# Two-layer cross-attention, 32 batches on one core: first masks spread by a product, opening fills and projections regrouped, last third one-hots on VectorE

## What was changed

First masks: two rows of group 0's and of group 1's mask are loaded by ScalarE's queue; VectorE turns them into keep rows (in keepb) and mask rows (in idxb, which is not yet in use), TensorE spreads each keep row over the partitions by a product with ones, and ScalarE copies it to keepb. The masks of all batches are computed later on GpSimd and stored to DRAM at step -4. Fills: GpSimd fills half of kst[0], VectorE the zeros of vpad. Order: group 1's projections move from steps -12, -11 to -10, -9; group 0's v and second-layer k and v from step -9 to steps -2, -1 and 1, with their copies, residuals and the constant c0. Some stack copies and loads change queue or place. Even maxima from j = 4 are turned in ps_prep instead of ps_l, with the waits that follow. The third one-hots of K, M and L go from GpSimd to VectorE, and the squares of x1 of K from GpSimd and VectorE to ScalarE.

```diff
     def prep_slot(g):
-        return (-16, -12)[g] if g < 2 else 8 * g - 16
+        return (-16, -10)[g] if g < 2 else 8 * g - 16
...
         def max_row_bank(j):
-            return ps_l if j < NP - 1 else ps_a
+            if j == NP - 1:
+                return ps_a
+            return ps_l if j % 2 or j < 4 else ps_prep
...
+        def first_rows(tensors, g):
+            return tensors[g][32 * g:32 * g + 2, :]
... (SyncE)
-            sp.dma_start(mask_ld[:, :], mask).then_inc(mask_in, 16)
+            sp.dma_start(wqk[:, :, :], w_qk).then_inc(wqk_in, 16)
             load_x(0)
-            sp.dma_start(wqk[:, :, :], w_qk).then_inc(wqk_in, 16)
             load_c(0)
-            sp.dma_start(mask0[:, :], flat_of(mask, 0).to_broadcast([P, GT])).then_inc(keep0_in, 16)
-            sp.dma_start(wrest[:, :, :], w_rest).then_inc(wrest_in, 16)
             load_x(1)
             load_c(1)
-            sp.wait_ge(masks_ok, 1)
-            sp.dma_start(mrow_scr, mrow32[:, :]).then_inc(mrow_wr, 16)
-            sp.dma_start(keep_scr, keep32[:, :]).then_inc(keep_wr, 16)
... (GpSimd)
+            pool.wait_ge(rows01_ok, 2)
+            pool.memset(kst[0][:, T // 2:, :], 1.0).then_inc(stack0_ok, 1)
             pool.memset(qst[1][:, :, :], 0.0).then_inc(stack_ok, 1)
             pool.memset(kst[1][:, :, :], 1.0).then_inc(stack_ok, 1)
+            pool.memset(qst[2][:, :, :], 0.0).then_inc(stack_ok, 1)
+            pool.memset(kst[2][:, :, :], 1.0).then_inc(stack_ok, 1)
...
-                if u == 7 and is_group(G - 1):
+                if u == 7 and is_group(G - 1) and G - 1 < K:
...
-            third_onehot(M)
...
-            third_onehot(L)
... (TensorE)
+                if i == 0:
+                    pe.wait_ge(keep01_ok, 2)
...
+            def keep_columns(g, bank):
+                nc.tensor.matmul(bank[:, :], ones[32 * g:32 * g + 1, 0:P], first_rows(keepb, g)[0:1, :], start=True, stop=True).then_inc(keep_ps, 1)
...
-                if n == -9:
-                    project_v(0, -1)
-                    project_kv(0, 0)
-                    project_kv(0, 1)
-                    pe.wait_ge(bv_ok, 1)
-                    nc.tensor.matmul(ps_tok[:, 0:P], bv_rep[:, :], woT, start=True, stop=True).then_inc(c0_ps, 1)
+                if n == FIRST:
+                    pe.wait_ge(ones_ok, 1)
+                    pe.wait_ge(rows01_ok, 1)
+                    keep_columns(0, ps_s)
+                    pe.wait_ge(wqk_in, 16)
...
+                if n == -2:
+                    project_v(0, -1)
+                if n == -1:
+                    project_kv(0, 0)
+                if n == 1:
+                    project_kv(0, 1)
+                    pe.wait_ge(bv_ok, 1)
+                    nc.tensor.matmul(ps_tok[:, 0:P], bv_rep[:, :], woT, start=True, stop=True).then_inc(c0_ps, 1)
... (ScalarE)
+                    if at == 0 and g < 2:
+                        act.wait_ge(keep_ps, g + 1)
+                        act.activation(keepb[g][:, :], (ps_s, ps_l)[g][:, :], ACT.Copy).then_inc(keep01_ok, 1)
... (VectorE)
-            nc.vector.memset(kst[0][:, :, :], 1.0).then_inc(stack0_ok, 1)
-            dve.wait_ge(mask_in, 16)
-            nc.vector.tensor_scalar(keep32[:, :], mask_ld[:, :], 0.0, None, ALU.not_equal)
-            nc.vector.tensor_scalar(mrow32[:, :], mask_ld[:, :], 0.0, MASKED / SCALE, ALU.is_equal, ALU.mult).then_inc(masks_ok, 1)
-            dve.wait_ge(keep0_in, 16)
-            nc.vector.tensor_scalar(keepb[0][:, :], mask0[:, :], 0.0, None, ALU.not_equal).then_inc(keep0_ok, 1)
+            dve.wait_ge(mask01_in, 32)
+            for g in range(2):
+                nc.vector.tensor_scalar(first_rows(keepb, g), first_rows((mask01, mask01), g), 0.0, None, ALU.not_equal)
+                nc.vector.tensor_scalar(first_rows(idxb, g), first_rows((mask01, mask01), g), 0.0, MASKED / SCALE,
+                                        ALU.is_equal, ALU.mult).then_inc(rows01_ok, 1)
+            nc.vector.memset(kst[0][:, 0:T // 2, :], 1.0).then_inc(stack0_ok, 1)
...
+                    if G - 1 == K:
+                        onehots(K, 2)
```

More of the change, by code:

```diff
@@ L84, in xattn_kernel @@
         rows_bc = sb("rows_bc", [P, 3, P])
-        ones = sb("ones", [2, GT], BF16)
+        ones = sb("ones", [34, GT], BF16)
         bv_rep = sb("bv_rep", [P, P])
@@ L93, in xattn_kernel @@
         mask_ld = sb("mask_ld", [B, S], I32)
-        mask0 = sb("mask0", [P, GT], I32)
+        mask01 = sb("mask01", [34, GT], I32)
         idx_ld = sb("idx_ld", [B, S], I32)
@@ L178, in xattn_kernel @@
         keep_wr, mrow_wr, idx_wr = sem("keep_wr"), sem("mrow_wr"), sem("idx_wr")
-        ones_ok, setup_ok, vpad_ok, stack0_ok, stack_ok, keep0_in, keep0_ok = [sem(n) for n in (
-            "ones_ok", "setup_ok", "vpad_ok", "stack0_ok", "stack_ok", "keep0_in", "keep0_ok")]
+        ones_ok, setup_ok, vzero_ok, vpad_ok, stack0_ok, stack_ok, keep_ps = [sem(n) for n in (
+            "ones_ok", "setup_ok", "vzero_ok", "vpad_ok", "stack0_ok", "stack_ok", "keep_ps")]
         ones_in = sems("ones_in", 3)
+        mask01_in, rows01_ok, keep01_ok = sem("mask01_in"), sem("rows01_ok"), sem("keep01_ok")
         wt_ok, bv_ok, c0_ps, c0_ok = sem("wt_ok"), sem("bv_ok"), sem("c0_ps"), sem("c0_ok")
@@ L212, in kv_bank @@
                 return (ps_l, ps_s)[half]
-            return (ps_prep, ps_l)[half]
+            return (ps_prep, ps_l if g > 1 else ps_tok)[half]
         def kv_term(g, half, t):
@@ L299, in load_idx @@
                 need(sp, oh2_ok, g - 1)
+                if g < 2:
+                    sp.wait_ge(k_st[g], 16 * K_COPIES)
                 sp.dma_start(idxb[g % 2][:, :], flat_of(idx_scr, g).to_broadcast([P, GT])).then_inc(idx_in[g % 2], 16)
@@ L307, in stack_free @@
                 else:
-                    sp.wait_ge(stack0_ok, 2)
+                    sp.wait_ge(stack0_ok, 1)
             def stack_term(stack, term, rows, landed):
@@ L324, in mask_rows @@
             def mask_rows(g):
+                row = first_rows(idxb, g)[:, None, :] if g < 2 else flat_of(mrow_scr, g)[:, None, :]
                 sp.dma_start(kst[g % 3][MASK_ROW:MASK_ROW + HALF + 1:HALF, :, :],
-                             flat_of(mrow_scr, g)[:, None, :].to_broadcast([2, T, GT])).then_inc(k_st[g % 3], 16)
+                             row.to_broadcast([2, T, GT])).then_inc(k_st[g % 3], 16)
             def max_rows(j):
@@ L363, in step @@
                         stack_q(g, 2)
+                        if g < 2:
+                            sp.wait_ge(rows01_ok, 2)
                         if g == 0:
+                            sp.wait_ge(stack0_ok, 3)
+                        if g == 2:
                             sp.wait_ge(mrow_wr, 16)
                         mask_rows(g)
[L367 to L375, removed]
                     if at == 2 and g >= 2:
@@ L381, in step @@
                         stack_k(g, 1)
-                    if at == 4 and g >= 2:
+                    if at == (4 if g >= 2 else 3):
                         sp.wait_ge(k_lo, g + 1)
                         stack_k(g, 2)
-                if n == -8:
-                    sp.wait_ge(idx32_ok, 1)
-                    sp.dma_start(idx_scr, idx32[:, :]).then_inc(idx_wr, 16)
+                if n == FIRST + 3:
+                    sp.dma_start(mask_ld[:, :], mask).then_inc(mask_in, 16)
+                    sp.dma_start(wrest[:, :, :], w_rest).then_inc(wrest_in, 16)
+                    load_cg(0)
+                    sp.dma_start(rows_bc[:, :, :].rearrange("p a n -> p (a n)"),
+                                 rows_in.rearrange("(b a) n -> b (a n)", b=1).to_broadcast([P, 3 * P])).then_inc(rows_loaded, 16)
+                    sp.dma_start(idx_ld[:, :], idx).then_inc(idx_ld_in, 16)
                 for g in range(2, NG):
@@ L392, in step @@
                         load_c(g)
+                        if g == 2:
+                            sp.wait_ge(keep_wr, 16)
                         load_keep(g)
@@ L397, in step @@
                         max_rows(j)
+                if n == -4:
+                    sp.wait_ge(masks_ok, 3)
+                    sp.dma_start(mrow_scr, mrow32[:, :]).then_inc(mrow_wr, 16)
+                    sp.dma_start(keep_scr, keep32[:, :]).then_inc(keep_wr, 16)
+                if n == -2:
+                    sp.wait_ge(idx32_ok, 1)
+                    sp.dma_start(idx_scr, idx32[:, :]).then_inc(idx_wr, 16)
+                    with nc.allow_non_contiguous_dma("two numbers a partition, once"):
+                        sp.dma_start(gb[:, :], rows_in[1:3, :].rearrange("a p -> p a")).then_inc(gb_in, 16)
                 if n == -8:
@@ L450, in _ @@
             alone(pool.memset(ln_eps[:, :], LN_EPS))
+            pool.wait_ge(rows01_ok, 2)
+            pool.memset(kst[0][:, T // 2:, :], 1.0).then_inc(stack0_ok, 1)
             pool.memset(qst[1][:, :, :], 0.0).then_inc(stack_ok, 1)
             pool.memset(kst[1][:, :, :], 1.0).then_inc(stack_ok, 1)
```

(98 more changed lines are left out.)

1 line of the change is left out of this document (removed).

## What the kernel has to compute

```python
# layer 0: B=32, S=128, D=128, H=16, head size 8
qh, kh, vh = heads(x @ Wq.T + bq), heads(ctx @ Wk.T + bk), heads(ctx @ Wv.T + bv)
attn = einsum('bhqd,bhkd->bhqk', qh, kh) / sqrt(8)
attn = where(mask[:, None, None, :] == 0, -1e9, attn)
out = einsum('bhqk,bhkd->bhqd', softmax(attn), vh) @ Wo.T + bo
x = layernorm(out + x) * ln_gamma + ln_beta
# layer 1
q = heads(rmsnorm(x, gamma_q) @ Wq1.T)
k, v = heads(rmsnorm(ctx, gamma_kv) @ Wk1.T), heads(rmsnorm(ctx, gamma_kv) @ Wv1.T)
near = abs(arange(128) - idx[:, :, None]) <= 1
w = where(near, square(relu(einsum('bhqd,bhkd->bhqk', q, k) / sqrt(8))), 0)
out = x + einsum('bhqk,bhkd->bhqd', w / maximum(w.sum(-1), 1e-6), v) @ Wo1.T
```

## Where the time went without the edit

| | |
|---|---|
| median of 3 runs | 269.63 us (268.7 to 269.75) |
| profiled execution | 269.79 us, span 268.0 us |
| PE, DVE, POOL, ACT busy | 78%, 73%, 71%, 67% of the span |

### Its profile

One profiled execution on the slowest core, in us unless ns is written; L12 is line 12 of the kernel. 1 busy time (PEld: TensorE's weight loads), 2 busy tenths in 40 slices (PEclk: granted clock), 3 DMA queues, 4 the chain that ended last, 5 costly groups with the idle time before them and its releaser, 6 DMA issues.

```text
span 268.0 us, 8153 instructions
## 1 busy us (share of the span) xinstructions
PE 209.3 (78%) x3170; PEld 164.4 (61%) x3170; DVE 195.7 (73%) x329; ACT 178.7 (67%) x376; POOL 191.3 (71%) x265
## 2 busy tenths in 40 slices
PE   3525549958958996999699969996889677999673
PEld 1105333836835895779577957795678556888562
DVE  6915675546665898788978897889678844866982
ACT  2223625896897799669966996699658852777501
POOL 8994114904959693999399939994895399779772
PEclk9875755899997999999999999999999997999997
DMA  6498723635534363236323642362020200301002
GB/s 135 168 227 217 173 73 99 175 97 152 166 85 137 103 181 87 80 99 198 106 83 100 188 121 78 103 166 76 2 65 4 61 2 4 101 1 42 4 0 80
DMA packets 33020, 27.05 MB, mean 101 GB/s; under 512 B 3174, under 2 KB 30678, under 8 KB 32982
## 3 DMA queue, kind: packets, MB, share of 16 engines
q1 hardware_dynamic: 31110, 24.96, 33.4%
q10 hardware_dynamic: 1872, 1.58, 2.8%
HBM read 11.51 MB, written 2.12 MB: 51 GB/s over the span
## 4 chain that ended last, share of the span: by engine, by line
POOL 30%; PE 23%; issue 16%; DVE 15%; ACT 7%; DMA 4%; SPq 3%; POOLq 0%; DVEq 0%; ACTq 0%
DVE negm L1234 6%; POOL kv L524 3%; POOL o L571 3%; DVE prod L1272 2%; POOL kvf L520 2%; PE ps_prep L707 2%; PE ps_l L803 2%; PE ps_tok L750 2%; PE ps_b L643 2%; POOL xb L531 2%; POOL x L584 2%; POOL tg L581 2%; DMA keepb<-keep_scr 2%; POOL onehot L589 2%; PE ps_prep L768 2%
## 5 line engine op out<-in xcount | busy, mean ns | idle before, releaser
L1234 DVE TENSOR_REDUCE negm<-ps_a 128x8 f32<-128x1024 f32 x60 | 73.2, 1220 | 27.1 <-PE ps_a L663 27.1
L1057 ACT ACTIVATE probs<-ps_b 128x1024 f32<-128x1024 f32 x64 | 65.3, 1020 | 20.2 <-PE ps_b L643 19.9
L643 PE MATMUL ps_b<-qst,kst 64*128 64x128 bf16 x512 | 26.3, 224 | 4.3 <-ACT probs L1057 2.4
L803 PE MATMUL ps_l<-kv,onehot 128*128 128x128 bf16 x288 | 22.0, 223 | 8.7 <-DVE prod L1272 3.6
L663 PE MATMUL ps_a<-kst,qst 62*128 62x128 bf16 x480 | 24.9, 225 | 2.6 <-DVE negm L1234 2.6
L803 PEld LDWEIGHTS ps_l<-kv,onehot 128*128 128x128 bf16 x288 | 18.2, 100 | 11.3 <-DVE prod L1272 5.2
L643 PEld LDWEIGHTS ps_b<-qst,kst 64*128 64x128 bf16 x512 | 15.0, 96 | 14.2 <-issue 7.3
L663 PEld LDWEIGHTS ps_a<-kst,qst 62*128 62x128 bf16 x480 | 16.8, 99 | 4.3 <-DVE negm L1234 2.6
L689 PE MATMUL ps_prep<-xT,wqk 128*128 128x512 f32 x16 | 12.4, 865 | 8.8 <-DMA wqk<-in_w_qk_dram 4.7
L571 POOL TENSOR_TENSOR o<-prod 128x256 f32<-128x256 f32 x14 | 10.3, 735 | 12.3 <-DVE prod L1272 12.3
L520 POOL TENSOR_TENSOR kvf<-kvf,kv 128x512 f32<-128x512 f32 x16 | 18.5, 1161 | 0.0
(11 more groups left out here) (184 smaller groups left out, 591.2 us busy)
## 6 DMA issues: line engine op xcount, KB each, us to landing
qst<-q SPq DMA_DIRECT2D x48, 128.0 KB, 2.4
kst<-k SPq DMA_DIRECT2D x36, 128.0 KB
xT<-in_xT_dram SPq DMA_DIRECT2D x8, 256.0 KB, 3.3
cT<-in_ctxT_dram SPq DMA_DIRECT2D x8, 256.0 KB, 2.8
cg<-in_ctx_dram SPq DMA_DIRECT2D x8, 256.0 KB, 4.2
xres<-in_x_dram SPq DMA_DIRECT2D x8, 256.0 KB, 4.2
out_dram<-outg SPq DMA_DIRECT2D x7, 256.0 KB, 2.6
kst<-k ACTq DMA_DIRECT2D x12, 128.0 KB
```

The lines of the kernel that those rows point to most:

```text
L643: last = nc.tensor.matmul(ps_b[:, 512 * e + (t % 4) * P:512 * e + (t % 4 + 1) * P], kst[p][rows, t, at:at + S], qst[p][rows, t, at:at + S] ...
L803: last = nc.tensor.matmul(bank[:, P * j:P * (j + 1)], onehot[g % 2][:, j, S * i:S * (i + 1)], kv1[:, b % (4 * GROUP), t, P * which:P * (wh ...
L1057: act.activation(probs[b % 3][:, 1024 * c:1024 * (c + 1)], ps_b[:, :], ACT.Exp, scale=SCALE).then_inc(exp_ok, 1)
L1234: nc.vector.tensor_reduce(negm[j % 2][:, b % 2, :, 4 * c:4 * c + 4], max_bank(i)[:, :].rearrange("p (e t k) -> p e t k", e=2, t=4), AX.X, ...
```

## Timing with the edit

New time over old: 0.9489, so faster.

The changed kernel takes 255.28 us (median; 254.36 to 255.96) against 269.26 us for the kernel before on the same chip: a ratio of 0.9489, 95% interval 0.945 to 0.9529, so 14 us less where 7.5 were forecast. The profiled execution's span fell from 268.0 to 252.6 us, 15.4 us. The forecast range (258 to 267 us) does not hold it.

The account below looks back on a forecast made before the run. The prediction took the opening to be bounded by a serial chain, not any engine's load. From 269.6 us it subtracted 6 (opening) and 1.5 (tail), the bank counted as zero, for about 262 us, range 258 to 267.

Parts of the forecast that it names:

- First scores near 17.5 us instead of 28.7: Opening: group 0's scores start once its stacks have landed, about 9 us of copies after rq near 7.5; some 11 us sooner.
- a serial chain: Opening before the first scores: mask work, rq, stack copies, group 1's preparation and group 0's products bound it, not any engine's load.
- VectorE sat in the masks until 10.2 us: Opening: mask work holds VectorE, so rq starts only at 10.54; the change frees it about 3 us earlier, rq near 7.5.
- 5 us charged for the v products and the second layer's k and v products: Steps -2, -1 and 1: moved products, in order with the scores on TensorE at clock 0.66, give back 5 us.
- Even maxima turned in another PSUM bank counted as zero: Even maxima, turned in another bank: no gain or loss, 0 us.
- the groups behind the opening only shifted: Groups after the opening: they run in a fixed order and should only be shifted.
- added waits of half a microsecond a group: Later groups: new waits between ps_prep, ps_l and selections add half a microsecond or more each; with crowded steps, near 272 us.
- the first selection of group K 2 to 3 us sooner, 1.5 after what is given back: Tail: with the one-hot on VectorE, K's selection starts 2 to 3 us sooner; added one-hots and TensorE work leave 1.5 us.

## Review

### Why the prediction was right in its direction and too small in its size

The main cause of the 14 us is the opening, worth about 7 us: with the old opening and both later parts of the change the kernel took 261.73 us against 255.28, a ratio of 0.9752 against 0.9489. The bank of the even maxima gave about 3 us (with the turn put back in ps_l the ratio is 0.9596), and the third one-hots with K's squares about 3 us (put back, 0.9626). By ratios the three are 7.1, 2.9 and 3.7 us, 13.7 together; by the profiled spans 7.6, 3.9 and 2.9, by the medians 6.5, 2.3 and 2.3. Each is known to a microsecond or two, and the order of the two smaller ones is open.

- **First scores near 17.5 us instead of 28.7.** Right: 17.64 us. The prediction named a serial chain from the masks through rq (what is left of q behind its first bf16 term) and the copies of group 0, and a serial chain it was: with the first masks 4.27 us later the first scores came 4.16 us later and the end of the span 3.5 us later, and with 256 KB more traffic at the front the first scores did not move (17.69 us). In the changed kernel it runs through TensorE, though: masks, the product that spreads the keep row (3.81 us), the projections of q and k behind it (from 4.42), the masked k (8.21), its copies.
- **Why VectorE sat in the masks until 10.2 us.** The prediction took this as the length of the mask work. The timeline of the kernel before shows a wait:

```profile
6.63 3.51 POOL L452 MEMSET kst<- 128x4096 bf16 x1
...
7.25 3.03 DVE L1221 TENSOR_SCALAR mrow<-mask_ld 32x128 bf16<-32x128 int32 x1
10.08 2.28 POOL L454 MEMSET vpad<- 128x2048 f32 x1
10.21 0.40 DVE L1223 TENSOR_SCALAR keepb<-mask 128x512 bf16<-128x512 int32 x1
...
13.15 1.81 POOL L454 MEMSET vpad<- 128x2048 f32 x1
```

  Two mask operations of 32x128 are drawn with 3.04 and 3.03 us (from 7.17 and 7.25) and both end just behind GpSimd's fill of kst, which ends at 10.14; the next one, of 128x512 and so four times as long in each partition, took 0.40 us, and the GpSimd fill drawn beside it took 2.28 us where the next of the same size took 1.81. After, no large fill of GpSimd runs beside the masks, and the four mask operations, of 2x512, take 0.41 us each. The Trainium skill, "SBUF — State Buffer", section "Who interferes with whom", says that a VectorE operation in a mode that uses two SBUF ports, which tensor_scalar can enter, shares a pair of ports with GpSimd, and that whichever issues first holds the pair for its whole instruction while the other stands still. The trace agrees with that rule: the two operations, from SBUF to SBUF, began within a GpSimd fill of 3.51 us and ended with it. No run here changed the fill alone, so this reading is argued from the traces and not isolated. Nor is it the whole delay: the third mask operation also needed a load issued at 2.59 us that landed 5.6 us later, near 8.2 (6.7 us later, near 9.3, in the run with the old opening put back). Without the wait rq could have started 1 to 2 us sooner, an estimate from these landings and the 10.21 us of that operation.
- **5 us charged for the v products and the second layer's k and v products, moved behind the first scores.** Right in kind, nearly right in size: of the 11.04 us at the first scores 8.07 were left at step 0 and 6.64 at step 16, so 4.4 us were given back. With the old order of projections and the new masks the first scores came 4 us later but the span ended only 1.1 us later. So within the opening the order is worth little and the earlier masks and what goes with them the rest, 6.5 of 7.6 us by the spans (260.2 against 253.7 us; 5.5 of 6.5 by the medians). Of that the start of rq (10.52 us with the old masks, 7.37 with the new ones in the old order) explains about 2.7 us at the rate of the run with the masks held back (3.15 us times 3.5 / 4.13). No run splits the other 3.8, but the two traces show where much of it arose: by group 1's masked k the distance has grown from 3.15 to 5.34 us (21.88 against 16.54). With the old masks the first term of group 0's q is ready at 7.48 us, yet SyncE issues its copies only at 11.20, behind the stores of the masks (7.25 and 7.33 with the new masks), and group 1's masked k waits 0.20 us for its keep rows, which come back from DRAM.
- **Even maxima turned in another PSUM bank counted as zero, and the groups behind the opening only shifted.** Wrong, and the first step that failed. TensorE had waited 0.67 us in each of five groups for ScalarE's last copy out of ps_l, with the scores behind that wait; the period of a group fell from 26.94 to 26.25 us. With the turn put back the wait and a period of 26.92 us returned, and step 56 came 3.91 us later. The forecast even named added waits of half a microsecond a group as the danger: the waits added by the change cost nothing that shows, and one was removed.
- **Tail: the first selection of group K 2 to 3 us sooner, 1.5 after what is given back.** The mechanism was right and the term too small. Nearly all of the 2.94 us of idle TensorE was gained: the exponentials of steps 57 and 58 lie 2.86 us apart, 5.56 with GpSimd's third one-hots and K's squares put back. VectorE's extra one-hots (part of a block of four in 2.19 us) lay beside TensorE's products and gave nothing back that shows. In the kernel before the same pair of steps lay 7.10 us apart, with a granted clock of 0.66 behind the gap; whether the gap brought that on stays open, as the clock stayed at 1.00 behind an equal gap in the run with the one-hots and squares put back. So 1.5 us of the 15.4 between the two profiled spans go with a clock that no run ties to the change.

In sum, the forecast was 6 + 0 + 1.5 = 7.5 us; the runs gave about 7 + 3 + 3.7 by the ratios. The zero for the bank, 3 us short, and the 1.5 for the tail, 2.2 us short, carry the time below the range.

### What to carry to other kernels

Before a bank change is counted as zero, look in a steady period for the one in-order wait on the engine that writes the bank: 0.67 us of idle time, repeated in five groups, was worth about as much as the tail. A start delay in an opening made of one chain goes through to the end (3.5 of 4.27 us here), while work moved from ahead of the first useful product into steps with room returns less than it seems: 4 us at the first scores, about 1 at the end. When a small operation is drawn much longer than a larger one of its kind, ask what it waits for before counting it as work.

### What the runs showed of the hardware that was not expected

- Two 32x128 operations on VectorE stretched to 3.04 us beside a GpSimd fill, while memsets and an operation that reads PSUM did not stretch beside such fills: in the kernel after rq took 0.75 us at 7.31, inside a GpSimd fill from 6.31 to 9.83, and a fill of vpad on VectorE took 1.76 us at 14.26, inside one from 13.21 to 16.72, as it did at 3.36 with no GpSimd fill beside it in the run with the masks held back.
- The same idle gap of 2.94 us on TensorE was followed by a granted clock of 0.66 in one kernel and of 1.00 in another; and the same opening gave first scores at 28.68 and at 27.30 us, with the last pair of k and v products at 1.91 and 1.03 us.
